# Expert and gate bias carried by row 127 of the weights instead of a bias matmul and a bias add

### What does this kernel compute?

```python
def _layernorm(x, axis=-1, eps=1e-05):
    m = jnp.mean(x, axis=axis, keepdims=True)
    v = jnp.var(x, axis=axis, keepdims=True)
    return (x - m) / jnp.sqrt(v + eps)

x = _layernorm(x + _L0_attn_ref(x, ...), axis=-1)          # 4096 tokens x 128
# _L0_ffn_ref(x, gate_w, gate_b, expert_w, expert_b), 8 experts of 128 x 128
gate_logits = jax.nn.softmax(x @ gate_w + gate_b, axis=-1)
selected = (gate_logits >= THRESHOLD).astype(x.dtype)
weights = gate_logits * selected
weights = weights / where(sum(weights) == 0, 1, sum(weights))
for e in range(E):
    out = out + weights[:, e:e + 1] * (x @ expert_w[e] + expert_b[e])
x = _layernorm(x + out, axis=-1)
```

### What does the change do?

The tokens' value 127 is minus the sum of the other 127, so it can be dropped from the product if row 127 of each weight matrix is subtracted from the other rows. The freed row 127 of the transposed tokens is set to one, and row 127 of the weights holds the bias. The bias matmul of each expert half and the addition of the gate bias go; the split of the expert bias into three bf16 rows goes with them. New are a second load of weight row 127, broadcast to 127 partitions, for experts and gate, one subtraction for each, and two fills on GpSimd at the start. The copies and subtractions that make the transposed tokens now write 127 rows.

```diff
-                sp.dma_start(row_bias_sb[:, :], row_bias.to_broadcast([P, ROWB])).then_inc(ld["row_bias"], 16)
-                sp.dma_start(exp_raw.rearrange("p (e n) -> p e n", n=DIM), expert_w.rearrange("e d n -> d e n")
+                sp.dma_start(row_bias_sb[:, :], row_bias[:, 0:DIM].to_broadcast([P, DIM])).then_inc(ld["row_bias"], 16)
+                sp.dma_start(exp_raw.rearrange("p (e n) -> p e n", n=DIM)[0:TOP, :, :],
+                             expert_w[:, 0:TOP, :].rearrange("e d n -> d e n")).then_inc(ld["exp"], 16)
+                sp.dma_start(exp_last[0:TOP, :].rearrange("p (e n) -> p e n", n=DIM),
+                             expert_w[:, TOP:DIM, :].rearrange("e d n -> d e n").to_broadcast([TOP, EXPERTS, DIM])
                              ).then_inc(ld["exp"], 16)
-                sp.dma_start(bias_raw[:, :], expert_bias.to_broadcast([96, EXPERTS * DIM])).then_inc(ld["exp_bias"], 16)
-                sp.dma_start(pick_sb[:, :], pick).then_inc(ld["pick"], 16)
-                sp.dma_start(gate_sb[:, :], gate_w).then_inc(ld["gate"], 16)
+                sp.dma_start(exp_raw[TOP:P, :], expert_bias).then_inc(ld["exp"], 16)
+                sp.dma_start(gate_sb[0:TOP, :], gate_w[0:TOP, :]).then_inc(ld["gate"], 16)
+                sp.dma_start(gate_last[0:TOP, :], gate_w[TOP:DIM, :].to_broadcast([TOP, EXPERTS])
+                             ).then_inc(ld["gate"], 16)
+                sp.dma_start(gate_sb[TOP:P, :], row_bias[:, DIM:DIM + EXPERTS]).then_inc(ld["gate"], 16)
...
+            pool.memset(x1T_hi[96:P, :, :].bitcast(F32), 1.0).then_inc(ones_set, 1)
+            pool.wait_ge(ones_set, 1)
+            pool.memset(x1T_lo[96:P, :, :].bitcast(F32), 0.0).then_inc(ones_set, 1)
+            pool.wait_ge(ones_set, 2)
...
-                if at(g, u, -1, 2):
-                    pool.memset(bias_rows[:, :], 0.0).then_inc(bias_zeroed, 1)
...
-                nc.scalar.copy(x1T_hi[:, 2 * b:2 * b + 2, :].rearrange("p t q -> p (t q)"), ps_x1T
+                nc.scalar.copy(x1T_hi[0:TOP, 2 * b:2 * b + 2, :].rearrange("p t q -> p (t q)"), ps_x1T[0:TOP, :]
...
             def split_experts():
-                dve.wait_ge(ld["exp"], 16)
+                dve.wait_ge(ld["exp"], 48)
+                nc.vector.tensor_tensor(exp_raw[0:TOP, :], exp_raw[0:TOP, :], exp_last[0:TOP, :], ALU.subtract
+                                        ).then_inc(exp_based, 1)
+                dve.wait_ge(exp_based, 1)
...
-            def split_bias(i):
-
-                dve.wait_ge(ld["exp_bias"], 16)
-                wait(dve, bias_step, 2 * i)
-                nc.vector.tensor_copy(bias_part[:, :], bias_raw[:, :]).then_inc(bias_step, 1)
-                dve.wait_ge(bias_step, 2 * i + 1)
-                dve.wait_ge(bias_zeroed, 1)
-                nc.vector.tensor_copy(bias_rows[32 * i:32 * i + 1, :], bias_part[32 * i:32 * i + 1, :]
-                                      ).then_inc(bias_set, 1)
-                nc.vector.tensor_tensor(bias_raw[:, :], bias_raw[:, :], bias_part[:, :], ALU.subtract
-                                        ).then_inc(bias_step, 1)
-                dve.wait_ge(bias_set, i + 1)
-
             def split_gate():
-                dve.wait_ge(ld["gate"], 16)
+                dve.wait_ge(ld["gate"], 48)
+                nc.vector.tensor_tensor(gate_sb[0:TOP, :], gate_sb[0:TOP, :], gate_last[0:TOP, :], ALU.subtract
+                                        ).then_inc(gate_based, 1)
+                dve.wait_ge(gate_based, 1)
...
-                nc.vector.tensor_tensor(logit[:, :, :], ps_gate.rearrange("p (t e) -> p t e", e=EXPERTS),
-                                        row_bias_sb[:, DIM:ROWB].unsqueeze(1).to_broadcast([P, 2, EXPERTS]), ALU.add
-                                        ).then_inc(logit_copied, 1)
+                nc.vector.tensor_copy(logit[:, :, :], ps_gate.rearrange("p (t e) -> p t e", e=EXPERTS)
+                                      ).then_inc(logit_copied, 1)
...
-                if isinstance(g, int) and g == 0 and u >= 5:
-                    split_bias(u - 5)
...
-                mm(bank, pick_sb[:, :], bias_rows[:, cols], start=True, stop=False)
-                mm(bank, x1T_hi[:, t, :], exp_hi[:, cols], start=False, stop=False)
+                mm(bank, x1T_hi[:, t, :], exp_hi[:, cols], start=True, stop=False)
                 mm(bank, x1T_hi[:, t, :], exp_lo[:, cols], start=False, stop=False)
                 mm(bank, x1T_lo[:, t, :], exp_hi[:, cols], start=False, stop=True).then_inc(moe_ready, 1)
```

More of the change, by code:

```diff
@@ L32 @@
 QUAD = 4 * P
-ROWB = DIM + EXPERTS
+TOP = DIM - 1
 KINDS = (0, 1, 3, 2)
@@ L69, in post_norm_layer @@
         identb_sb = sb("identb_sb", [P, P], BF16)
[L70 to L74, removed]
+        exp_last = sb("exp_last", [P, EXPERTS * DIM])
+        gate_last = sb("gate_last", [P, EXPERTS])
+        row_bias_sb = sb("row_bias_sb", [P, DIM])
         zero = sb("zero", [P, 1])
@@ L148, in post_norm_layer @@
         ld = {k: sem(f"ld_{k}") for k in ("wqk0", "wqk1", "wqk23", "wv", "wout", "exp", "gate", "norm", "pmk", "pmv",
-                                          "mask", "ident", "identb", "pick", "row_bias", "exp_bias")}
+                                          "mask", "ident", "identb", "row_bias")}
         pm_placed = sem("pm_placed")
@@ L161, in post_norm_layer @@
         exp_split = sem("exp_split")
-        bias_step = sem("bias_step")
-        bias_zeroed = sem("bias_zeroed")
-        bias_set = sem("bias_set")
+        exp_based = sem("exp_based")
+        gate_based = sem("gate_based")
+        ones_set = sem("ones_set")
         pmv_mult = sem("pmv_mult")
@@ L531, in round_x1 @@
                 act.wait_ge(x1T_ready, 2 * group + b + 1)
-                nc.scalar.copy(x1T_hi[:, 2 * b:2 * b + 2, :].rearrange("p t q -> p (t q)"), ps_x1T
+                if isinstance(group, int) and group == 0 and b == 0:
+                    act.wait_ge(ones_set, 2)
+                nc.scalar.copy(x1T_hi[0:TOP, 2 * b:2 * b + 2, :].rearrange("p t q -> p (t q)"), ps_x1T[0:TOP, :]
                                ).then_inc(x1_rounded, 1)
@@ L698, in split_x1T @@
                 dve.wait_ge(x1_rounded, 2 * group + b + 1)
-                nc.vector.tensor_tensor(x1T_lo[:, 2 * b:2 * b + 2, :].rearrange("p t q -> p (t q)"), ps_x1T,
-                                        x1T_hi[:, 2 * b:2 * b + 2, :].rearrange("p t q -> p (t q)").bitcast(F32),
+                if isinstance(group, int) and group == 0 and b == 0:
+                    dve.wait_ge(ones_set, 2)
+                nc.vector.tensor_tensor(x1T_lo[0:TOP, 2 * b:2 * b + 2, :].rearrange("p t q -> p (t q)"),
+                                        ps_x1T[0:TOP, :],
+                                        x1T_hi[0:TOP, 2 * b:2 * b + 2, :].rearrange("p t q -> p (t q)").bitcast(F32),
                                         ALU.subtract).then_inc(x1_split, 1)
@@ L1110, in step @@
                     if at(g, u, 1, AT_GATE[0]):
-                        pe.wait_ge(ld["pick"], 16)
                         pe.wait_ge(exp_split, 1)
                         pe.wait_ge(gate_split, 1)
-                        pe.wait_ge(bias_set, 3)
+                        pe.wait_ge(ones_set, 2)
                     gate(*pair(g, u, AT_GATE), copied)
```

### Where does the old version spend its time?

How to read it: one execution, slowest core, us unless ns; L and a number is a source line. 1 busy time by engine, 2 the same in 40 slices (tenths; PEclk the granted TensorE clock), 3 DMA queues, 4 the chain that set the end, 5 groups by cost and what they waited for, 6 DMA issues and landing times.

```text
span 531.5 us, 17937 instructions
## 1 busy us (share of the span) xinstructions
PE 473.4 (89%) x6320; PEld 386.8 (73%) x6320; DVE 382.9 (72%) x950; ACT 371.3 (70%) x1635; POOL 359.2 (68%) x457
## 2 busy tenths in 40 slices
PE   1947888989999999999999999999999999888772
PEld 0535677768887888788887888788878888677651
DVE  4944598666778877688776788687777887754575
ACT  4357777877788777787787787887787777677210
POOL 2635646666778787867787786877786777744444
PEclk9987999999999999999999999999999999999966
DMA  7244533434333433333343333333333332310001
GB/s 210 73 102 117 140 102 75 101 83 109 77 98 85 107 76 91 95 88 99 90 102 79 101 87 94 89 107 78 88 96 85 102 94 72 81 49 10 13 1 30
DMA packets 104183, 46.19 MB, mean 87 GB/s; under 512 B 76496, under 2 KB 95440, under 8 KB 104112
## 3 DMA queue, kind: packets, MB, share of 16 engines
q1 hardware_dynamic: 104112, 45.19, 33.1%
HBM read 9.77 MB, written 2.10 MB: 22 GB/s over the span
## 4 chain that ended last, share of the span: by engine, by line
PE 46%; DVE 14%; POOL 11%; ACT 9%; issue 9%; SPq 5%; DMA 4%; POOLq 0%; DVEq 0%; ACTq 0%
PE ps_o L1035 6%; ACT prob L571 6%; DVE prod L807 6%; PE ps_p L1025 5%; SPq L384 4%; PE ps_t L1010 4%; PE ps_qk L965 4%; PE ps_s L1069 4%; PE ps_qk L967 3%; PE ps_qk L966 3%; DMA x_in<-in_x 3%; POOL roped L480 3%; POOL roped L486 2%; POOL prob_seg L422 2%; DVE z L763 2%
## 5 line engine op out<-in xcount | busy, mean ns | idle before, releaser
L571 ACT ACTIVATE prob<-ps_s,neg_max 128x80 f32<-128x80 f32 x512 | 160.2, 354 | 4.0 <-DVE neg_max L829 4.0
L807 DVE TENSOR_TENSOR prod<-ps_qk,angle 128x512 f32<-128x512 f32 x248 | 155.8, 680 | 8.7 <-PE ps_qk L967 8.0
L480 POOL TENSOR_TENSOR roped<-prod 128x512 f32<-128x512 f32 x64 | 82.4, 1288 | 102.9 <-DVE prod L807 102.8
L586 ACT COPY values<-ps_v 64x256 f32<-64x256 f32 x256 | 94.0, 367 | 38.3 <-PE ps_v L953 35.2
L571 ACT ACTIVATION_READ_ACCUMULATOR prob<-ps_s,neg_max 128x1 f32 x512 | 119.8, 234 | 0.0
L829 DVE TENSOR_REDUCE neg_max<-ps_s 128x8 f32<-128x640 f32 x64 | 52.5, 820 | 57.5 <-PE ps_s L1069 57.3
L422 POOL TENSOR_TENSOR prob_seg<-prob,rden 128x512 f32<-128x512 f32 x64 | 66.9, 1045 | 29.0 <-DVE rden L868 29.0
L486 POOL TENSOR_TENSOR roped<-prod 128x512 f32<-128x512 f32 x64 | 82.9, 1295 | 0.0
L519 ACT COPY probT_seg<-ps_t 128x512 f32<-128x512 f32 x64 | 37.5, 586 | 62.5 <-PE ps_v L1014 62.3
L1035 PE MATMUL ps_o<-probT_seg,values 64*64 64x64 f32 x2048 | 73.5, 221 | 0.1
L1035 PEld LDWEIGHTS ps_o<-probT_seg,values 64*64 64x64 f32 x2048 | 64.7, 134 | 7.9 <-issue 0.3
(11 more groups left out here) (116 smaller groups left out, 905.4 us busy)
## 6 DMA issues: line engine op xcount, KB each, us to landing
kT<-roped SPq DMA_DIRECT2D x256, 64.0 KB, 2.1
qT<-roped SPq DMA_DIRECT2D x252, 64.0 KB, 2.0
x_in<-in_x SPq DMA_DIRECT2D x8, 256.0 KB, 2.9
x_res<-in_x SPq DMA_DIRECT2D x8, 256.0 KB, 3.1
out_dram<-r_x SPq DMA_DIRECT2D x16, 128.0 KB, 1.9
angle<-in_cos SPq DMA_DIRECT2D x16, 64.0 KB, 2.2
angle<-in_sin SPq DMA_DIRECT2D x16, 64.0 KB, 2.5
qT<-in_wqk SPq DMA_DIRECT2D x2, 256.0 KB, 5.6
```

The costliest lines, as they stand in the source:

```text
L480: pool.tensor_tensor(roped[:, q, 0, :], prod[:, r, 0, :], prod[:, r, 1, :], ALU.subtract).then_inc(add_done[0], 1)
L571: last = nc.scalar.activation(prob[:, r, i, :], score[:, i % 2, i // 2, :], ACT.Exp, bias=neg_max[:, r, i:i + 1], accum_out=den[:, r, i:i ...
L586: last = nc.scalar.copy(values[DH * hp:DH * hp + DH, (u + LEAD_QK) % JOBS, s, :, :].rearrange("p c d -> p (c d)"), ps_v[SEG * s:SEG * s + ...
L807: last = nc.vector.tensor_tensor(prod[:, r, k, :].rearrange("p (t q) -> p t q", q=P), bank[:, part, :].rearrange("p (t q) -> p t q", q=P), ...
```

### How long did it take before?

| what | value |
|---|---|
| time, median of 3 (lowest to highest) | 534.32 us (532.66 to 534.53) |
| the profiled execution's own time | 533.35 us |
| its span in the profile | 531.5 us |
| busy: TensorE matmul (PE) | 473.4 us, 89% |
| busy: TensorE weight load (PEld) | 386.8 us, 73% |
| busy: VectorE (DVE) | 382.9 us, 72% |
| busy: ScalarE (ACT) | 371.3 us, 70% |
| busy: GpSimd (POOL) | 359.2 us, 68% |
| mean granted clock of TensorE | 0.974 |

### Faster or slower?

Run time went up by 9.2%.

The kernel after takes 583.82 us (median of 4, 579.49 to 585.89) against 534.4 us for the kernel before (median of 4): ratio 1.0922, 95% interval 1.0855 to 1.099. It is slower by some 49 us, while every busy sum of the page is the same or smaller.

What follows compares the result with a forecast made beforehand. The prediction took TensorE to set the pace from about 95 us to the drain, with VectorE as busy in the first group. It summed 534.3 - 9 - 2.5 + 0.3 to about 523 us, range 517 to 529.

Steps and rivals of the forecast that it cites:

- the three more issues and the broadcast load: On SyncE's queue, in the first group: these land before VectorE needs them, 0 to 0.5 us lost, 0.3 in the sum.
- slower case: Projection, rotation and row moves pace the steps, TensorE's freed time becomes waits, VectorE stalls for later weight rows: near 536 us.
- The two gains forecast: 9 us from the removed bias matmuls and 2.5 us from the first group, where VectorE splits the bias.
- The bias matmul, 9 us forecast: Expert halves before the drain: 56 matmuls at 0.23 us, 12.9 us of work, 70% kept; eight in the drain give nothing.
- The bias split on VectorE, 2.5 us forecast: First group, 66 to 95 us: 9.3 us of VectorE work goes, a 1.2 us subtraction comes; 2.5 us gained.

### Why was the prediction wrong?

The forecast was 523 us, 517 to 529; the kernel after took 583.82 us.

**The main cause: two loads of 127 partitions.** The change loads the expert weights as rows 0 to 126 and the broadcast of row 127 to 127 partitions. Each of the two 508 KB loads takes about 25 us: 508 KB / 25.94 us is 20 GB/s. The DMA share between 77 and 99 us, where nothing else moves, is 0.07 of 16 engines, 1.1 engines' time, against 0.80 between 50 and 56.5 us of the kernel before, which loads 128 rows. SyncE's queue didn't get past them: the issues behind the two loads took 25.94 and 24.06 us instead of about 0.5, the moves of rotated queries and keys behind those came 51 us late (103.65 instead of 52.67 us), and TensorE waited 48.7 us for one of them, once, in the first group. With the same change and loads of 112, 15 and 128 partitions the kernel took 533.96 us, 1.0004 of the time before (0.9981 to 1.0027); with only the load of the kernel before cut into 127 rows and 1, and nothing else of the change, it took 559.37 us in one execution, 25.5 us more.

**The step that failed** is the sentence that the three more issues and the broadcast load land before VectorE needs them and cost 0 to 0.5 us. They cost about 50 us: 583.82 us with these loads, 533.96 with the same data in 112, 15 and 128 partitions. The prediction counted the issues (two are new, not three) and asked whether the rows come in time for VectorE, and not how long a load of 127 rows takes or what it holds up. Its slower case had named later weight rows, but had put the wait on VectorE, and gave it some 2 us together with a step that other work paces; what waited was the queue, and through it TensorE. The two gains forecast were too large as well, so that even with the loads mended the time, 533.96 us, lies above 529.

**The bias matmul, 9 us forecast: 2 to 3 us.** The forecast took 0.23 us for each of 56 bias matmuls, with eight more in the drain as worth nothing, and kept 70% of the sum. In the trace of the kernel before 13 of the 64 start behind 490 us, and the price of 0.23 us was too high. With the bias matmul alone taken out of the kernel before, which leaves the expert bias out of its result, it took 531.81 us against 533.85, 0.9948 of the time before (0.9927 to 0.9969). An expert half behind the attention matmuls went from 1.01 to 0.89 us, and the rows of the weight loads fit that: the first product's weight load of 0.19 us, which had run beside the bias matmul, now stands ahead of the half, where the bias matmul's 0.10 us load had stood. The prediction had seen that the next matmul, with its longer weight load, would pay for the change from the matmuls ahead, but put no price on the longer load and left the whole 0.23 in the sum. And of the eight steps of a group, in the kernels with the next group's input loaded early, only four got shorter, by 0.12 to 0.20 us; the other four took as long as with the matmul or up to 0.13 us longer, among them step 6, where TensorE waited 0.37 us for GpSimd instead of 0.17. That TensorE was recorded busy for 245.4 of 250 us did not mean that such waits were absent: the recorded length of a matmul reaches 0.16 us past the start of the next (0.39 us recorded, 0.23 us from start to start) and covers short ones.

**The bias split on VectorE, 2.5 us forecast: no gain.** 9.3 us of VectorE's work went, and in the profiled execution with the loads mended step 7 of the first group (counted from 0) got 1.4 us shorter, 6.40 instead of 7.82. But the split came in three parts of 3.1 us in three steps, and the new subtraction stands with the rounding in one step: 3.9 us on end instead of 2.7. There TensorE stood for 3.4 us, where it had stood for 1.6; its granted clock fell to 0.68 in the next 4 us, and that step took 11.06 instead of 7.60 us. The first group as a whole took 58.5 instead of 56.6 us. Over whole runs, the change with the loads mended took 533.96 us and the kernel before without its bias matmul 531.81 us, ratios of 1.0004 and 0.9948 to the time before: that leaves a loss of 2 to 3 us for all the rest of the change. That the long step is most of it is read from one profile of each kernel and wasn't tested by itself. That this loss and the matmul's gain cancel almost exactly is chance.

**What wasn't the main reason.** Step 1 of each group waits for the load of the next group's input, and got longer when the other steps got shorter. With that load issued two steps earlier, the step was 7.93 us with the bias matmul and without it, and the matmul was worth 2.5 us (533.42 against 530.88 us); with the late load it was worth 2.0 us between the medians and 2.8 by the ratio. So the late load costs some 0.4 us of a group before the change, but it does not explain the missing 6 us or more. In single executions it can cost more: in the profiled one without the bias matmul, the slowest of ten, step 1 took 9.28 us instead of 8.35.

### What carries over to other kernels?

Leaving one row out of a load cost more here than the work that it saved: 128 rows landed 6.3 us after their issue, and behind 127 rows the queue stood for some 25 us. Here the same rows as loads of 112 and 15, and the broadcast to all 128 partitions with the last one unused, took that cost away. What a removed matmul gave back here is the difference from start to start across the whole sequence, 0.12 us and not 0.23 at an expert half, and it shortened only four of a group's eight steps; in one of the others TensorE waited 0.37 us for GpSimd instead of 0.17. Work taken off a helping engine in three steps gained nothing where more work in one step made TensorE wait 3.43 us instead of 1.57, as one profile of each kernel reads.

### What did the runs show of the hardware that was not expected?

The 508 KB loads to 127 partitions, which moved at 20 to 22 GB/s, held the next issue on the same queue, even one of 4 KB to one partition: it took 24.06 us in the kernel after, and in the kernel before with its load cut that of a single row took 25.87 us. It isn't the issue of the long load that looks long in the profile (0.35 us), but the next one's.

The gate's two loads to 127 partitions, 4 KB each, moved at the same share. Two windows of the kernel after, with no engine at work, and the DMA packets of each:

```profile
98.00:102.30 4.30, 0.00 (x0) 0.00 (x0) 0.00 (x0) 0.00 (x0) 0.00 (x0) 0.50 0.08 24
102.60:104.40 1.80, 0.00 (x0) 0.00 (x0) 0.00 (x0) 0.00 (x0) 0.00 (x0) 0.50 0.07 4
```

```profile
DMA packets 184, 0.10 MB, mean 24 GB/s; under 512 B 0, under 2 KB 183, under 8 KB 183
DMA packets 232, 0.01 MB, mean 4 GB/s; under 512 B 232, under 2 KB 232, under 8 KB 232
```

In the second the small loads move, at a share of 0.07. The issue behind the gate's 127 rows took 2.33 us, and 0.39 us where those rows came as 112 and 15 and it went to 128 partitions itself; but the issue stood from 100.45 us on, and up to 102.3 us, 1.85 of its 2.33 us, no packet under 512 B moved: these are the expert row's broadcast, whose rows are 512 bytes long, and the gate's are 32. So that length isn't shown to be due to the gate's load. Behind the broadcast of the gate's last row the next issue took 0.78 us with 127 partitions and 0.28 us with 128.

VectorE's first operation on the expert weights took the longer time in both orders seen: the rounding took 1.47 us when it came first and 0.69 when it came behind the subtraction, which then took 2.00 us, where the subtraction of the same width at the end took 1.23. Fresh data is not what the longer operations have in common: the three roundings of the bias took 1.45 us each, though only the first of them reads what a load has written. What they have in common in the traces is GpSimd: during the first 0.9 us of each longer one it was at work on the rotated rows (in the kernel before from 69.69 for 1.29 us, the rounding from 70.06), and during the shorter ones it stood idle (until 73.35 us, the subtraction from 71.56 for 1.23). That GpSimd is the cause was not tested by itself.
